# Five units of the next layer, not four, run at the layer turn with a provisional power of two

### Which function is being tuned?

```python
def gat(h, mask, W, lw, lb, a):          # the last two layers; the first has slope 0.01 and no elu
    Wh = h @ W
    u = Wh @ lw[:C] @ a
    v = Wh @ lw[C:] @ a
    e = leaky_relu(u + v.T + lb @ a, 0.2)
    att = softmax(where(mask, e, -9e15), axis=1)
    return elu(att @ Wh)

h = relu(layernorm(x));  x = x + softmax(where(adj > 0, leaky_relu(s + d.T, 0.01), -1e9)) @ (h @ W0) + bias
h = relu(layernorm(x));  x0 = h;  outs = [h]
for i in range(2):
    h = 0.2 * x0 + 0.8 * gat(h, adj > 0, W[i], lw[i], lb[i], a[i]);  outs.append(h)
x = x + concat(outs) @ mlp_w + mlp_b
```

### What was edited?

`NEAR` goes from 4 to 5, and the order of VectorE's and ScalarE's work at the turn is rewritten around it. Units 5 to 7 are built with the final power: `exps` for them now waits for the largest v of the whole layer, and `rescale` of these three is gone. The corrections of the third to the fifth stored unit move into the second block, and so does the exponent of the rows. The row `U` of the second block is fetched at the end of the layer before, and in the first layer after unit 2 instead of unit 6. ScalarE gets a dummy activation at the start; the addition of EPS in the layer norm goes from GpSimd to VectorE; the normalisation of `hn` in the first layer is two wide operations instead of four narrow ones.

```diff
-TURN_SIGNS, TURN_MASKS, KNOWN, NEAR = 6, 5, 6, 4
+TURN_SIGNS, TURN_MASKS, KNOWN, NEAR = 6, 5, 6, 5
...
-                            if layer:
+                            if layer and g < EARLY:
                                 pe.wait_ge(y_ready, y_scaled(layer, g))
                             else:
-                                pe.wait_ge(y_built, g + 1)
+                                pe.wait_ge(y_built, layer * NG + g + 1)
...
                     near(layer + 1, 3)
+                    near(layer + 1, 4)
...
             act.wait_ge(cleared, 4)
+            act.activation(z[:, 0:1], half_one[:, :], ACT.Identity)
             normalise(0)
...
                     exps(layer, EARLY, EARLY, NG)
-                    group_signs(0, 0, TURN_SIGNS, layer)
+                    group_signs(0, 0, TURN_SIGNS, layer, (0, 1))
                     high(layer, EARLY)
                     high(layer, EARLY + 1)
                     mid(layer, EARLY)
+                    group_signs(0, 0, TURN_SIGNS, layer, (2, 3))
+                    mid(layer, EARLY + 1)
                     act.wait_ge(factor_ready, layer)
...
-                        if b < NB - 1 and g == (6 if b == 0 else ACT_FETCH_AT):
+                        if b < NB - 1 and (b or not layer) and g == (2 if b == 0 else ACT_FETCH_AT):
                             fetch(at + 1)
...
                 if layer < 2:
+                    act.wait_ge(act_signs, unit(layer, *LAST, NG - 1) + 1)
+                    fetch((layer + 1) * NB + 1)
...
                 dve.sem_inc(factor_ready, 1)
+                rescale(layer, NEAR - 1)
                 product(layer, EARLY)
                 product(layer, EARLY + 1)
-                rescale(layer, NEAR)
                 rest(layer, EARLY)
+                next_masks(layer, EARLY)
+                rest(layer, EARLY + 1)
+                rescale_again(layer, 0)
                 dve.wait_ge(bits_used, unit(layer, 0, 0, NEAR - 1) + 1)
...
-                if layer:
-                    q_of(layer, EARLY, EARLY, NG)
...
+                link(dve.tensor_scalar(V[:, :], Q[:, :], MAGIC, LN2, ALU.subtract, ALU.mult))
+                dve.tensor_scalar(qln[:, :, EARLY if layer else 0], V[:, :], -1.0, SHIFT * LN2, ALU.mult, ALU.add).then_inc(q_ready, 1)
                 if layer:
-                    factors(layer, Q, slice(0, QC + 1))
+                    factors(layer, Q, slice(EARLY, EARLY + 1))
                     after_factors(layer)
                 else:
                     convert_and_join(BY_TOP)
                     product(0, 0)
-                    convert_and_join(BY_TOP + 1)
                     rest(0, 0)
...
+                    def first_of_layer():
+                        sum_of_h()
+                        product(layer, EARLY + 2)
+                        take(layer - 1, *LAST, 1)
+                        for g in (EARLY + 1, EARLY + 2):
+                            neg_of(g)
+                            positive(g)
+                            if g == EARLY + 1:
+                                rest(layer, EARLY + 2)
+                        rescale_again(layer, 1)
+                        copy_u(layer, 1)
+                        dve.wait_ge(mean_psum, layer + 1)
+                        dve.tensor_copy(mean[:, 0:C], bank(1, 2)[:, 0:C]).then_inc(mean_ready, 1)
+                        row_exponents()
...
+                        if layer and b == 1 and g + 2 < NEAR:
+                            rescale_again(layer, g + 2)
```

More of the change, by code:

```diff
@@ L131, in build @@
         near_Q = sb("near_Q", [P, 2], F32)
-        q = sb("q", [P, 2, QC + 1], F32)
+        q = sb("q", [P, 2, QC], F32)
         qln = sb("qln", [P, 2, QC], F32)
@@ L135, in build @@
         V = sb("V", [P, 2], F32)
-        lift = sb("lift", [P, 2, QC + 1], F32)
-        factor = sb("factor", [P, 2, QC + 1], I32)
+        lift = sb("lift", [P, 2, QC], F32)
+        factor = sb("factor", [P, 2, QC], I32)
         hsum = sb("hsum", [P, 2, NB + 1], F32)
@@ L324, in y_scaled @@
         def y_scaled(layer, m):
-            return (layer - 1) * NG + m + 1
+            return (layer - 1) * EARLY + m + 1
         def before(pair, u):
@@ L624, in _, with rstd @@
                                base=0, pattern=[[-1, P]], channel_multiplier=1).then_inc(const_ready, 1)
-            def rstd(n, to, var):
-                pool.wait_ge(var_ready, n + 1)
+            def rstd(n, to, var=None):
+                if var is not None:
+                    pool.wait_ge(var_ready, n + 1)
+                    pool.sem_inc(pool_passed, 1)
+                    pool.tensor_scalar(to, var, EPS, None, ALU.add).then_inc(var_raised, 1)
+                pool.wait_ge(var_raised, n + 1)
                 pool.sem_inc(pool_passed, 1)
-                pool.tensor_scalar(to, var, EPS, None, ALU.add).then_inc(var_raised, 1)
-                pool.wait_ge(var_raised, n + 1)
                 pool.tensor_tensor(to, to, minus_half[:, 0:to.shape[1]], ALU.pow).then_inc(rstd_ready, 1)
@@ L676, in row_rstd @@
                 def row_rstd(pair, u, half=None):
-                    rstd(QUARTERS + nth(pair, u, half), small[:, 2, tt(half)], mv[:, tt(half), 1])
+                    rstd(QUARTERS + nth(pair, u, half), small[:, 2, tt(half)])
                 if layer == 2:
@@ L834, in _ @@
                         sums_k = ps[:, 0, 2:4, k * PARTS * E1:(k + 1) * PARTS * E1]
-                        last = act.activation(sums_k, sums_k, ACT.Identity, scale=factor[:, k, QC:QC + 1].bitcast(F32))
+                        last = act.activation(sums_k, sums_k, ACT.Identity, scale=factor[:, k, EARLY:EARLY + 1].bitcast(F32))
                     last.then_inc(near_scaled, 1)
-                    mid(layer, EARLY + 1)
                     group_signs(0, 0, TURN_SIGNS + 1, layer)
@@ L850, in signs_of @@
                         i = b * NG + g - ACT_LATE + AHEAD
-                        if at == 0 and AHEAD <= i and by_act(i):
-                            convert(i)
                         if at == 0 and g >= FIRST_SIGNS:
                             group_signs(pair, u, g, layer)
+                            if AHEAD <= i and by_act(i):
+                                convert(i)
                             mid(0, g)
@@ L859, in signs_of @@
                             group_signs(pair, u, g, layer)
-                        if b == 0 and g == (0 if layer else 3):
+                        if (b, g) == ((1, 3) if layer else (0, 3)):
                             act.wait_ge(exps_in, layer + 1)
@@ L864, in signs_of @@
                             convert(i)
-                        if b == 0 and layer and g == 7:
+                        if b == 1 and layer and g == 2:
                             store_u(layer, 1)
@@ L961, in copy_u, with moments @@
                 dve.tensor_copy(urows[0:t.stop - t.start, :], bank(n if layer else 1, 3)[0:t.stop - t.start, 0:P]).then_inc(u_copied, 1)
-            def moments(n):
+            def moments(n, within=None):
                 t = range(quarter(n).start, quarter(n).stop)
@@ L968, in moments @@
                 link(last)
+                if within:
+                    within()
                 for i in t:
@@ L998, in _, with take_attention @@
             dve.tensor_copy(cc[:, 1:3], bank(1, 2)[:, 0:2]).then_inc(prep_copied, 1)
-            moments(3)
-            dve.wait_ge(prep_psum, 2)
-            dve.tensor_copy(rhs[:, :, C:C + 2], bank(0, 3)[:, 0:6].rearrange("p (l k) -> p l k", l=LAYERS)).then_inc(prep_copied, 1)
+            def take_attention():
+                dve.wait_ge(prep_psum, 2)
+                dve.tensor_copy(rhs[:, :, C:C + 2], bank(0, 3)[:, 0:6].rearrange("p (l k) -> p l k", l=LAYERS)).then_inc(prep_copied, 1)
+            moments(3, take_attention)
             normalise(2)
@@ L1008, in q_of @@
                 alpha = ALPHA[layer]
-                dve.wait_ge(vu_ready, m1 if layer == 0 else epi(layer - 1, *LAST, 1) + 1 if m1 == NG else epi(layer - 1, 0, 0) + m1)
+                dve.wait_ge(vu_ready, m1 if layer == 0 else epi(layer - 1, 0, 0) + m1)
                 link(dve.reduce_max(vmax[:, :], vu[:, m0 * GT:m1 * GT, 0], AX.X))
@@ L1057, in rescale_again @@
                     yk = y[:, :, k * PARTS * E1:(k + 1) * PARTS * E1]
-                    last = dve.tensor_scalar(yk, yk, factor[:, k, QC:QC + 1].bitcast(F32), None, ALU.mult)
+                    last = dve.tensor_scalar(yk, yk, factor[:, k, EARLY:EARLY + 1].bitcast(F32), None, ALU.mult)
                 last.then_inc(y_again, 1)
@@ L1072, in near_scale @@
                 link(dve.tensor_scalar(near_Q[:, 1:2], bank(0, 3)[:, 2 * P:2 * P + 1], ALPHA[layer] / LN2, MAGIC, ALU.mult, ALU.add))
-                dve.tensor_scalar(q[:, :, QC], near_Q[:, :], SHIFT, None, ALU.subtract)
+                dve.tensor_scalar(q[:, :, EARLY], near_Q[:, :], SHIFT, None, ALU.subtract)
                 factors(layer, near_Q, slice(0, NEAR))
@@ L1119, in after_factors @@
```

(41 more changed lines are left out.)

### What did one profiled run look like?

How to read it: one execution, slowest core, us unless ns; L and a number is a source line. 1 busy time by engine, 2 the same in 40 slices (tenths; PEclk the granted TensorE clock), 3 DMA queues, 4 the chain that set the end, 5 groups by cost and what they waited for, 6 DMA issues and landing times.

```text
span 690.7 us, 16459 instructions
## 1 busy us (share of the span) xinstructions
PE 597.5 (87%) x6515; PEld 568.1 (82%) x6515; DVE 596.1 (86%) x1368; ACT 520.6 (75%) x929; POOL 78.3 (11%) x79
## 2 busy tenths in 40 slices
PE   3647779969798878979999999969889999999975
PEld 2546779969787867869999999968879999999965
DVE  5898899999999987899789999988898877887672
ACT  4679889979979997658776788788666767566850
POOL 5000010121413212020011112110010000000000
PEclk9999999999999998999999999999989999999999
DMA  9984798869796500000000000000010000000000
GB/s 315 341 354 174 243 356 306 333 255 355 294 334 258 191 2 17 1 17 17 18 16 2 17 17 17 1 17 1 2 32 1 25 25 24 3 24 24 9 1 17
DMA packets 16200, 76.96 MB, mean 111 GB/s; under 512 B 3002, under 2 KB 4346, under 8 KB 7930
## 3 DMA queue, kind: packets, MB, share of 16 engines
q1 hardware_dynamic: 11776, 69.34, 26.4%
q10 hardware_dynamic: 4346, 6.56, 3.2%
HBM read 74.79 MB, written 1.10 MB: 110 GB/s over the span
## 4 chain that ended last, share of the span: by engine, by line
PE 51%; DVE 23%; ACT 14%; issue 7%; DMA 2%; POOL 2%; ACTq 0%; DVEq 0%; POOLq 0%
PE ps L511 46%; ACT signs L746 11%; PE ps L468 3%; DVE room L1312 3%; DVE room L1292 3%; DVE S L1202 2%; DMA U<-u_rows_dram 2%; ACT oddbits L776 2%; DVE yf L1029 1%; DVE num L1216 1%; PE ps L454 1%; DVE yf L1023 1%; DVE S L1207 1%; POOL small L631 1%; DVE mask L935 1%
## 5 line engine op out<-in xcount | busy, mean ns | idle before, releaser
L746 ACT ACTIVATE signs<-U,vc 128x512 int8<-128x512 f32 x672 | 421.7, 711 | 15.1 <-DMA U<-u_rows_dram 6.4
L511 PE MATMUL ps<-Y,room 128*128 128x195 bf16 x4096 | 377.5, 253 | 50.3 <-DVE room L1292 22.9
L511 PEld LDWEIGHTS ps<-Y,room 128*128 128x128 fp8e4 x4096 | 359.1, 99 | 63.8 <-issue 46.9
L1312 DVE SCALAR_TENSOR_TENSOR room<-mask,signs 128x512 uint32<-128x512 uint32 x182 | 130.5, 717 | 33.2 <-issue 19.6
L1292 DVE SCALAR_TENSOR_TENSOR room<-mask,room 128x512 uint32<-128x512 uint32 x182 | 127.3, 699 | 1.0
L511 PE MATMUL ps<-room 128*128 128x195 bf16 x1024 | 94.0, 250 | 9.2 <-DVE room L1292 4.0
L511 PEld LDWEIGHTS ps<-room 128*128 128x128 fp8e4 x1024 | 88.3, 98 | 12.0 <-issue 6.1
L511 PE MATMUL ps<-Yodd,room 128*128 128x195 bf16 x1024 | 90.4, 247 | 2.3 <-DVE room L1292 2.1
L511 PEld LDWEIGHTS ps<-Yodd,room 128*128 128x128 fp8e4 x1024 | 87.3, 97 | 3.5 <-DVE room L1292 2.5
L1202 DVE TENSOR_REDUCE S<-ps 128x260 f32<-128x780 f32 (+1 forms) x54 | 44.9, 873 | 20.7 <-PE ps L511 20.5
L1141 DVE TENSOR_SCALAR signs<-U,nvc 128x512 uint8<-128x512 f32 x96 | 47.5, 495 | 0.0
(11 more groups left out here) (133 smaller groups left out, 421.1 us busy)
## 6 DMA issues: line engine op xcount, KB each, us to landing
room<-adj_dram SPq DMA_DIRECT2D x64, 1024.0 KB, 6.9
U<-u_rows_dram ACTq DMA_DIRECT2D x24, 256.0 KB, 3.2
X<-x_dram SPq DMA_DIRECT2D x4, 256.0 KB, 4.3
out_dram<-X SPq DMA_DIRECT2D x7, 128.0 KB, 3.1
out_dram<-X SPq DMA_DIRECT2D x2, 64.0 KB, 1.7
rhs<-mlp_w_dram ACTq DMA_DIRECT2D x2, 48.0 KB, 4.5
rhs<-w_dram SPq DMA_DIRECT2D x2, 48.0 KB, 4.5
signs<-wT_dram ACTq DMA_DIRECT2D x1, 48.0 KB, 3.7
```

Of the source, the lines that this page charges most:

```text
L511: last = pe.matmul(bank(u, i)[:, k * PARTS * E1:(k + 1) * PARTS * E1], weights(s, which, jj, i), yhat(layer, j, k), start=(j == 0 and k == ...
L746: last = act.activation(s8[:, jj * BW:(jj + 1) * BW], urow(layer, pair, u), ACT.Sign, bias=vc[:, layer % 2, j:j + 1])
L1312: dve.scalar_tensor_tensor(out=slot(s, 0), in0=edges(pair, g), scalar=bit, in1=signs[:, g % TSLOTS, :], op0=ALU.bitwise_and, op1=ALU.bitwi ...
```

### How fast was the old version?

| what | value |
|---|---|
| time, median of 3 runs | 690.02 us (689.08 to 692.15) |
| profiled execution, own time | 692.58 us |
| its span | 690.7 us |
| PE busy | 597.5 us (87%) |
| DVE busy | 596.1 us (86%) |
| ACT busy | 520.6 us (75%) |
| chain that ended last | PE 51%, DVE 23%, ACT 14%, issue 7% |

### Did it help?

New time over old: 0.9871, so faster.

The new kernel takes 681.51 us (median of 4 runs, 680.21 to 682.18) against 689.93 us for the kernel before: a ratio of 0.9871, with an interval of 0.9843 to 0.9898. In the other group of experiments the kernel before took 692.64 us, within 0.3 us of 692.39.

What follows compares the result with a forecast made beforehand. It took TensorE to be fed by VectorE at the turn and VectorE to stay the limit in the first layer. Two turns, 6 us, and the first layer, 4 us, sum to 10 us: 680 us, range 674.5 to 686.

Steps and rivals of the forecast that it cites:

- the two turns: Turns into the second and third layers: 3 us less at each, 6 us for both.
- the first layer: Early table load, earlier row fetch, shorter start of the first unit and normalisation: counted as 4 us for all.
- perhaps 1 us: First layer: the shorter start of the first unit and the normalisation together add perhaps 1 us.
- the early table load: Start of the first layer: the early table load takes 1.3 us off the first normalisation.
- The fetch of the second row: First layer: fetching the row earlier takes up to 1.6 us off ScalarE's wait.
- one of its two reasons: At the turn, unit 4 follows unit 3 without TensorE's 2.20 us wait for the rescaled sums, done near 299.4 us.
- the other reason: At the turn, three rescalings of 0.75 us leave VectorE's queue; first mask at about 311 us instead of 315.5.
- The size of the turn: Each turn: 4.5 us less, 1.5 us given back by three corrections moved into the second block, leaving 3 us.
- The way to the other side: Late final power costs units 5 to 7 3 us a turn, second block loses 3 more: about 694 us; slower 0.04.

Runs made afterwards that it cites:

- the other group of experiments: New kernel with everything the change does to the first layer put back, measured beside the kernel before: 689.28 us against 692.64 us.
- with four units: New kernel with four units instead of five under the provisional power, unit 4 rescaled by the factor from the final power: 681.88 us against 681.61 us.

### Why the prediction held its time, and which steps missed

The forecast was 680 us in a range from 674.5 to 686; 681.51 us came out. The total held, but the shares did not: 6 us were expected from the two turns and 4 us from the first layer, and it was 3.4 us and about 7.7 us. With all of the first layer put back the kernel took 689.28 us against 692.64 us before. The turns gave 2.6 us less than forecast and the first layer 3.7 us more, so that the total came so close is in part luck.

- **Main cause: the row arithmetic of the first layer**, that is, EPS added on VectorE instead of GpSimd, and `hn` made by two wide operations instead of four narrow ones. The forecast counted it with the start of the first unit as "perhaps 1 us". Put back alone it made the kernel 686.64 us, 5.0 us above the new kernel's 681.61 us. This was the mis-sized term. With it put back, VectorE stopped in each of seven blocks for up to 1.4 us, 8.9 us in all, behind a chain on GpSimd whose first link, the addition of EPS to four numbers a partition, took 2.26 us on average. On VectorE that addition costs 0.17 us, and these stops are gone. Part of them became waiting for ScalarE: all of VectorE's waits from 60 to 264 us fall from 11.1 to 6.0 us. The list of waits of the kernel before had the stops already (from 60 to 264 us VectorE, busy 191.58 of 204 us, waited 5.7 us for GpSimd, in five stops); the forecast did not use it. No run put the addition and the wide form back apart; the rows give the wide form no gain, 10.5 us busy against 10.6.
- **The start.** 1.3 us were counted for the early table load, and a little for the order of the first unit; put back alone, the two cost 2.9 us (684.46 us). The traces divide it: the layer's scale reaches VectorE at 29.03 instead of 30.18 us, and the first unit's next step, ahead of which a conversion had stood with a wait of 1.14 us for its data, comes 3.8 instead of 5.3 us after it. The two edits were not run apart. The first product is at 36.20 instead of 39.43 us, and this lead stayed until the end.
- **The fetch of the second row.** Up to 1.6 us were expected; fetched late again, the kernel takes 681.55 us, no change. The wait of 1.60 us before was real, but in the new kernel the row that is fetched late still lands before ScalarE needs it. With all of the first layer put back, ScalarE waited 1.84 us again, yet the start and the row arithmetic alone account for that run (2.9 and 5.0 us of 7.7 us).
- **The turn: one of its two reasons was worth nothing.** The forecast let unit 4 follow unit 3 without TensorE's wait, and it let VectorE have its first mask of the second block earlier, with three rescalings less in its queue. Unit 4 does run without a wait, at 288.83 us. But that is worth nothing that shows: with four units, and the wait of 2.41 us back, the time is 681.88 us. In the first turn the second block begins when VectorE has worked off its queue; TensorE waits 1.40 us for its mask there with four units and with five. In the kernel before, VectorE's last rescaling released TensorE's last unit of the first block at 312.49 us, and it ended at 315.39 us, just behind the mask at 315.26 us. What is left to shorten the turn is the other reason, a shorter queue. From the scale on VectorE (L1150 before, L1163 after) to the end of the second block's first positive mask it is 22.2 us before (293.08 to 315.26) and 18.8 us after (285.58 to 304.34). By the rows, three rescalings of 0.75 us are gone from it, and two corrections less stand in it; these two were not put back one by one. Nor was the early fetch of the second block's row at the turn, which this order needs: VectorE reads that row 17.9 us after the transpose of the top (302.14 us), and before the change it came 19.4 us after it (311.12 us).
- **The size of the turn.** 4.5 us less and 1.5 us given back were forecast for each; the first turn shows 3.4 us less and 1.8 us given back, the second 2.6 us net. Counted from the transpose of the top, which is 7.5 us earlier in the new kernel, TensorE's units of the first turn end at what was 310.7 us, near the 310 us forecast; the mask was forecast at 311 us, is ready at 311.9, and the block begins at 312.1. What is given back lies in the second block, which takes 15.8 us to its transpose of `hn` instead of 14.0: VectorE is busy 15.75 of 15.78 us there with the three corrections among its work, and TensorE waits 1.49 and 0.29 us for its masks.
- **The way to the other side.** The forecast feared that units 5 to 7 would wait for their whole chain. TensorE does wait 2.67 us for the last part of unit 5, but this does not set the start of the second block in the first turn, as 1.40 us of waiting for VectorE's mask follow behind it.

On what GpSimd costs beside VectorE, the Trainium skill says in "SBUF — State Buffer", section "Who interferes with whom", that VectorE and GpSimd share ports to the memory, which in certain forms of instruction one of them holds for its whole instruction while the other waits. The traces agree with a wait of that kind: where the addition was put back on GpSimd it took 0.25 us on eight numbers a partition at the very start of the kernel and 2.26 us on four of them among VectorE's masks. No run here separated the port from other reasons.

### What carries over to other kernels?

When an engine is the limit of a stage, a short chain that leaves it, crosses to a slower engine and comes back can cost what the engine stands still at the return; read that from the list of waits over all blocks as an upper bound (here 8.9 us of stops were worth 5.0 us, since the next engine's wait came up behind them), and try moving even a tiny operation back to the busy engine if it shortens the chain. Filling a wait of one engine brings nothing where the next stage is released by another: first find which engine's last instruction releases the next stage, and count the work in its queue. Put back the parts of a large change one by one before crediting the part that gave it its name.

### What did the runs show of the hardware?

GpSimd's addition on 128x4 fp32 took 2.26 us on average and up to 2.82 us beside VectorE's masks and conversions in the kernel with the row arithmetic put back, and 1.72 us on average in the kernel before, against 0.25 us on 128x8 at the start. A delay shows on VectorE's side too: in the new kernel the same wide subtraction for `hn` took 1.36 us in the four blocks where GpSimd's subtraction for `Y` (L650) ran beside it, as at 172.30 us, and 0.43 us in two blocks where GpSimd was idle (at 91.33 and 116.14 us). GpSimd's subtraction took 1.99 us in these four blocks, and 1.13 us beside the narrow `hn`. This is where the gain of the wide form went: at 0.43 and 0.42 us for its two operations, seven blocks would take 6.0 us instead of 10.5, an estimate from these rows.

TensorE's matmuls were slower after some waits: in the first turn before the change the unit after a wait of 2.32 us took 4.52 us instead of 2.90 us, and from 285 to 320 us the granted clock was 0.95 of full speed; after the change it was 1.00 there. In the new kernel's second turn a unit after a wait of 2.67 us took 4.47 us, while after an equal wait in the first turn it took 2.90 us. The slow unit cost nothing that shows: the transpose of `hn` in the second block comes 36.2 us after the transpose of the top in both turns, as the 1.40 us of waiting for VectorE's mask in the first turn are absent in the second.
